# A recurrent cell and two local-attention layers on 8 cores: gate sums spread by DMA instead of by TensorE, biases added by VectorE, a new order of stages

## Chip, cores, metric

One Trainium2 chip, 8 NeuronCores, one launch. Every core runs the same program on its own 4 of the 32 sequences; nothing is exchanged. The metric is the device time of the slowest core in microseconds, lower is better.

## What is computed

Each sequence has 256 tokens of 128 features, float32 throughout. First comes an mLSTM block with 8 heads of 64:

```python
q, k, v = x @ Wq.T, (x @ Wk.T) / 8, x @ Wv.T           # 512 features each
i, f, o = exp(x @ Wi.T + bi), exp(x @ Wf.T + bf), sigmoid(x @ Wo.T + bo)
C_t = f_t * C_(t-1) + i_t * v_t k_t^T ;  n_t = f_t * n_(t-1) + i_t * k_t
h_t = C_t q_t / max(|n_t q_t|, 1) * o_t                # per head
out = layernorm(h) @ W_out.T
```

It is put between a normalisation in front and residual additions behind. Then two layers follow, each with token shift, a 128 to 1536 projection, l2-normalised and rotated q and k, attention in windows of 64 with one window of look-back, an output projection, and a gated GELU block (128 to 2x341 to 128), and at the end one more normalisation and addition.

The recurrence is not run step by step. With `cum` the running sum over time of the forget gate's logarithm (x @ Wf.T + bf), the weight of source s for target t is exp(cum_t - cum_s + i_s) where t >= s and 0 elsewhere. So a head is (decays * (k q^T)) applied to v: a matrix of 256 x 256 decays per head and sequence, of which the block of late sources and early targets is empty.

## The kernel before

Every core keeps its 4 sequences (`b0` to `b3`) in flight at once. The work is cut into stages (`heads_q`, `decays0`, `scores2`, ...), one per sequence and layer, and each engine walks its own list of stages. The list is the table `SLOTS` (L60 to L173): for each stage and engine a tuple with the slot of b0, b1, b2, b3, and `walk` sorts by slot. TensorE's results go to 8 PSUM banks; the string `BANKS` says which bank each use takes, in TensorE's order. A use waits until the bank's last reader is done.

The stages that the change touches, all in the first block:

- **Loads.** SyncE's queue issues x of b0 and b2 (L756), two slices of the mLSTM weights `mw`, k and v (L758), the biases (L759), `w_out_raw`, the rotary tables, then 3.1 MB of layer weights (L762 to L765). ScalarE's queue issues x of b1 (L1064), `cols` (L1065, gate weights and small columns), x of b3 (L1066), then slices q and o of `mw` (L1068).
- **Normalisation in front.** VectorE takes statistics (`x_stats`, L1128), GpSimd the inverse deviation (L869, L870), VectorE normalises (`x_norm`, L1134), TensorE turns the tile (`x_turn`, L472), ScalarE copies it to `nT` (L962). VectorE's order is: statistics of b1, of b3, of b2, then `x_norm` of b1, and the rest. TensorE's first stages are x_turn b1, heads_k b1, x_turn of b0, b3, b2, gates, heads_q b1.
- **Gates.** `gates` on TensorE (L491) gives 32 rows of input gates and 32 rows of forget gates for all four sequences. VectorE's scan makes `cum` (L1173), `gi` is i minus cum (L1176), and five more small operations (L1175 to L1180) split `cum` into three bfloat16 parts, `cum3`. `gi` is turned (L499) and becomes `src_bias` (L970), one column per head.
- **Decays.** TensorE spreads a row of `cum` over 128 partitions with a one-column selector `sel` as the stationary side (`spread_gates`, L534), two heads to a bank; ScalarE takes the exponential with `src_bias` as bias (L1003 for early sources and all 256 targets, L1004 for late sources and 128 targets) into `weights`; GpSimd masks the two diagonal blocks (L887). VectorE multiplies the decays by the scores (`weigh0`, L1191; `weigh1`, L1198).
- **Output gate.** TensorE makes x @ Wo.T (L521) and adds the bias with a second matmul, a matrix of ones by the three bfloat16 parts of the bias (L524). ScalarE takes the tanh of half of it out of PSUM (L986). The parts come from VectorE (`split_biases`, L1157 to L1160), and SyncE puts them in rows (L771).
- **Lent buffer.** `work[3]`, the decays' place of b3, first holds `w_out_raw` and the rotary tables, so the decays of b3 wait for `scale_weights`, `scale_tables` and `fold_biases`.
- **End.** The last stages on VectorE, in order: `mlp_down` of b2 (L1282), `final_stats` b2 (L1128), `final` of b3, `final` of b2 (L1134 and L1308, each two and two instructions). The last on TensorE are `mlp_down` b3 and b2 (L690).

Of the kernel before, what the change touches and what calls it, by code (L numbers as in the profile page):

```python
# [4 lines left out]
F32 = mybir.dt.float32  # L5
# [33 lines left out]
SPLIT = 3  # L39
NORM_SCALE = 256.0  # L40
BIAS_ROWS = 128
# [20 lines left out]
        "picks": (None, None, None, (  0,), None),  # L62
        "split_biases": (None, None, (  9,), None, (  0,)),
        "masks": (None, None, None, (  5,), None),
        "fold_biases": (( 15,), None, ( 13,), None, None),
        "scale_weights": (None, None, None, (  6,), None),
        "scale_tables": (None, None, None, (  8,), None),
    },
    MLSTM: {
        "x_turn": ((  2,   0,   4,   3), (  1,   0,   3,   2), None, None, None),  # L70
        "x_stats": (None, None, (  4,   0,   2,   1), (  3,   1,   4,   2), None),
        "heads_k": (( 10,   1,  41,   7), None, ( 12,  11,  33,  10), None, None),
        "x_norm": (None, None, (  6,   3,   7,   5), None, None),
        "heads_q": (( 11,   6,  48,  37), (  8,   4,  26,  20), None, None, None),
        "gates": ((  5,), None, (  8,), None, None),
        "gate_bias": ((  8,), (  5,), None, None, None),
        "decays0": (( 13,   9,  43,  30), (  9,   6,  23,  15), None, (  9,   7,  24,  17), None),
        "decays1": (( 17,  12,  55,  36), ( 10,   7,  36,  17), None, ( 11,  10,  29,  18), None),
        "heads_o": (( 19,  14,  67,  45), ( 13,  11,  40,  24), None, None, None),
        "heads_v": (( 23,  21,  71,  52), ( 14,  12,  44,  28), None, None, None),  # L80
# [9 lines left out]
        "head_stats": (None, None, ( 29,  28,  70,  61), ( 20,  15,  41,  36), None),  # L90
        "divide0": (None, None, None, ( 13,  12,  37,  30), None),
        "mlstm_project": (( 46,  40,  91,  83), None, ( 35,  30,  77,  66), ( 22,  19,  44,  39), None),
        "mlstm_residual": (None, None, ( 36,  32,  80,  71), ( 23,  21,  45,  42), None),
        "mlstm_out": (None, None, ( 39,  34,  82,  74), None, None),
        "divide1": (None, None, None, ( 16,  14,  38,  33), None),
# [170 lines left out]
def block_kernel(nc, x, mlstm_w, small, bias_rows, w_out_in, wqkv, wo, w1, w2, rotary, out):  # L266
    ctx = ExitStack()
    with ctx:
        def sb(name, shape, dt=F32):
# [166 lines left out]
        with nc.Block() as block:  # L436
# [369 lines left out]
            def _(pool):  # L806
# [17 lines left out]
                def selector(b, l):  # L824
                    link(g.memset(sel[:, :], 0.0))
                    for part in range(SPLIT):
                        ins = g.affine_select(out=sel[:, :], in_=sel[:, :], compare_op=ALU.not_equal, fill=1.0,
                                              base=-GR * part, pattern=[[-1, GR]], channel_multiplier=1)
                        if part < SPLIT - 1:
                            link(ins)  # L830
# [607 lines left out]
```

## Time and profile before

| | us |
|---|---|
| median of 3 runs (262.12 to 262.54) | 262.15 |
| the profiled execution | 261.97 |
| its span, slowest core (cores 257.7 to 259.9) | 259.9 |
| PE busy, 2442 matmuls | 240.3 |
| DVE busy / ACT busy / POOL busy | 180.1 / 179.4 / 149.5 |

PE is TensorE, DVE is VectorE, ACT is ScalarE, POOL is GpSimd, SPq and ACTq are the queues that issue DMAs. A float32 matmul is recorded as two. Matmuls overlap in the records, so their mean duration is more than what one adds to a chain of them; the chain that ended last gives the latter.

### The profile page before, as it was taken

To read this page: it belongs to the slowest core of one execution; us is meant where nothing else is said; L and a number is where in the kernel's file an instruction comes from. 1 tells how busy PE (TensorE), PEld (TensorE's weight loads), DVE (VectorE), ACT (ScalarE), POOL (GpSimd) and SP (SyncE) were. 2 spreads that over 40 slices of the span, in tenths; PEclk is the share of its full clock that TensorE was granted. 3 is DMA by queue.
4 is the path that set the end of the run, shared out by engine and by line. 5 is a ranking of instruction groups with operands and counts; after the bars stand their busy time and mean duration, and the time that the engine had idled before them with its cause. 6 is when DMAs were issued, how large, how long until landed. Compare 5 with 4: busy or idle time off the path is not lost.

```text
span 259.9 us, 6288 instructions; the slowest of 8 cores (257.7 to 259.9 us)
## 1 busy us (share of the span) xinstructions
PE 240.3 (92%) x2442; PEld 179.8 (69%) x2442; DVE 180.1 (69%) x400; ACT 179.4 (69%) x558; POOL 149.5 (58%) x160
## 2 busy tenths in 40 slices
PE   0299999999999999999998999999999999999991
PEld 0178745997565588855796776678775597898881
DVE  2419145867798978998896456987565987544685
ACT  1016865460968947998678998588998698897440
POOL 4350650365436998859978323998621998743222
PEclk9999999999999999999999999999999999999999
DMA  6992000000000000013011000030200001300011
GB/s 110 350 318 79 1 3 3 5 0 0 3 0 3 0 4 3 4 31 70 11 24 30 4 0 3 0 74 9 45 0 3 0 3 29 76 4 10 13 40 40
DMA packets 7733, 9.11 MB, mean 35 GB/s; under 512 B 3736, under 2 KB 5400, under 8 KB 7576
## 3 DMA queue, kind: packets, MB, share of 16 engines
q1 hardware_dynamic: 6984, 7.79, 11.4%
q10 hardware_dynamic: 720, 0.93, 1.0%
q8 instruction: 19, 0.31, 0.5%
q14 instruction: 10, 0.08, 0.1%
HBM read 5.57 MB, written 0.52 MB: 23 GB/s over the span
## 4 chain that ended last, share of the span: by engine, by line
PE 77%; ACT 14%; DVE 4%; DMA 3%; issue 1%; ACTq 0%; POOLq 0%; POOL 0%; DVEq 0%
PE bank L614 14%; PE bank L604 8%; ACT work L1048 7%; PE bank L509 6%; PE bank L521 6%; PE bank L624 4%; PE bank L646 4%; PE bank L656 4%; PE bank L576 3%; PE bank L550 3%; DMA x_in<-x 3%; PE bank L668 3%; PE bank L690 3%; PE bank L679 2%; PE bank L680 2%; ACT L1073 2%
## 5 line engine op out<-in xcount | busy, mean ns | idle before, releaser
L906 POOL TENSOR_TENSOR rotr<-prod 128x1024 f32<-128x1024 f32 x16 | 37.9, 2367 | 22.5 <-DVE prod L1251 21.3
L1048 ACT ACTIVATE work<-bank,nbias 128x128 f32<-128x128 f32 x128 | 45.6, 387 | 4.6 <-DVE nbias L1266 4.6
L614 PE MATMUL bank<-wqkv_sb,work 128*128 128x512 f32 x96 | 46.3, 607 | 0.5 <-ACT work L1017 0.4
L1251 DVE TENSOR_TENSOR prod<-bank,rot 128x1024 f32<-128x1024 f32 x32 | 38.5, 1213 | 8.2 <-ACT sqr L1025 7.4
L922 POOL TENSOR_TENSOR work<-work,rden 128x1024 f32<-128x1024 f32 x16 | 30.3, 1897 | 15.6 <-DVE rden L1278 15.6
L916 POOL TENSOR_TENSOR rotr<-rotr,rs 128x1024 f32<-128x1024 f32 x16 | 30.4, 1902 | 6.1 <-ACT rs L1032 5.1
L1048 ACT ACTIVATION_READ_ACCUMULATOR work<-bank,nbias 128x1 f32 x128 | 29.1, 228 | 0.0
L1266 DVE TENSOR_REDUCE nbias<-bank 128x4 f32<-128x512 f32 x32 | 21.3, 680 | 9.3 <-PE bank L646 9.2
L614 PEld LDWEIGHTS bank<-wqkv_sb,work 128*128 128x128 f32 x96 | 16.5, 189 | 15.1 <-issue 13.2
L1025 ACT ACTIVATE sqr<-bank 128x512 f32<-128x512 f32 x32 | 19.0, 605 | 6.3 <-PE bank L614 6.1
L869 POOL TENSOR_SCALAR veps<-stats 128x2 f32<-128x2 f32 x24 | 4.6, 193 | 31.2 <-DVE stats L1128 30.9
L1003 ACT ACTIVATE work<-bank,src_bias 128x256 f32<-128x256 f32 x32 | 15.9, 497 | 6.4 <-PE bank L534 6.4
L1257 DVE TENSOR_REDUCE ss<-sqr 128x16 f32<-128x1024 f32 x16 | 19.4, 1210 | 0.2
L870 POOL TENSOR_TENSOR rstd<-veps,minus_half 128x2 f32<-128x2 f32 x24 | 16.7, 697 | 2.0
L509 PE MATMUL bank<-nT,mw 128*128 128x256 f32 x64 | 16.8, 415 | 0.5 <-ACT nT L962 0.5
L624 PEld LDWEIGHTS bank<-ident,rotr 128*128 128x128 f32 x128 | 14.4, 141 | 4.0 <-issue 3.7
L656 PE MATMUL bank<-ident,work 128*128 128x128 f32 x128 | 16.8, 274 | 0.1
L646 PE MATMUL bank<-kT,qT 64*64 64x128 f32 (+1 forms) x512 | 16.8, 258 | 0.0
L624 PE MATMUL bank<-ident,rotr 128*128 128x128 f32 x128 | 16.8, 275 | 0.0
L887 POOL TENSOR_SCALAR_AFFINE_SELECT work<-work 128x512 f32<-128x512 f32 x16 | 9.7, 636 | 12.2 <-ACT work L1004 12.1
L656 PEld LDWEIGHTS bank<-ident,work 128*128 128x128 f32 x128 | 14.4, 141 | 3.0 <-issue 2.2
L472 PE MATMUL bank<-ident,th 128*128 128x128 f32 x24 | 5.3, 327 | 12.0 <-DVE th L1134 12.0
(139 smaller groups left out, 578.2 us busy)
## 6 DMA issues: line engine op xcount, KB each, us to landing
work<-v SPq DMA_DIRECT2D x16, 128.0 KB, 2.3
wqkv_sb<-wqkv_in SPq DMA_DIRECT2D x1, 1536.0 KB, 11.0
w_sb<-w_in SPq DMA_DIRECT2D x1, 684.0 KB, 13.2
mw<-mlstm_w_in SPq DMA_DIRECT2D x2, 256.0 KB, 8.2
mw<-mlstm_w_in ACTq DMA_DIRECT2D x2, 256.0 KB, 8.9
wo_sb<-wo_in SPq DMA_DIRECT2D x1, 512.0 KB, 12.2
out<-stream SPq DMA_DIRECT2D x8, 64.0 KB, 1.6
stream<-stream SPq DMA_DIRECT2D x8, 56.0 KB, 2.1
```

Source lines behind the costliest of these rows:

```text
L509: last = T.matmul(use.tile[:, e * SEQ:(e + 1) * SEQ], w[:, p2 * P:(p2 + 1) * P], nT[b][:, :], start=True, stop=True)
L604: last = T.matmul(use.tile[:, t * C:(t + 1) * C], hT[b, l][:, k, t * P:(t + 1) * P], w[:, k, :], start=(k == 0), stop=(k == 3))
L614: T.matmul(use.tile[:, :], sT[b][:, t * P:(t + 1) * P], wqkv_sb[:, l - 1, w * HD:(w + 1) * HD], start=True, stop=True))
L624: last = T.transpose(use.tile[:, k * P:(k + 1) * P], flat[:, k * P:(k + 1) * P], ident[:, :])
L646: last = T.matmul(outs[i][a:a + WINDOW, j, 0:n], q[:, t * P + a:t * P + a + WINDOW], k[:, at:at + n], start=False, stop=j == 3)
L656: last = T.transpose(use.tile[:, j * P:(j + 1) * P], probs[b][k][:, h, :], ident[:, :])
L906: g.tensor_tensor(rotr[j][:, :, :, :].rearrange("p w h (u e) -> p (w h) u e", u=2), first, second, ALU.add)\
L916: g.tensor_tensor(r, r, by, ALU.mult).then_inc(rot_ready[b].sem, 1)
L922: g.tensor_tensor(part, part, rsum[b][:, t, :].unsqueeze(2).broadcast_to([P, H, P]), ALU.mult)\
L1048: ins = A.activation(probs[b][t][:, h, :], use.tile[:, j * P:(j + 1) * P], ACT.Exp, bias=nbias[b][:, t, h:h + 1], accum_out=rsum[b][:, t, ...
L1251: V.tensor_tensor(prod[j][:, :, w, :, :], src, tab, ALU.mult).then_inc(use.free, 1)
L1266: V.tensor_reduce(nbias[b][:, t, i:H:2], wait_full(use)[:, :].rearrange("p (h t) -> p h t", h=4), axis=AXX, op=ALU.max, negate=True).then_ ...
```

## The change

The spreading of `cum` leaves TensorE. VectorE's scan result is stored to a DRAM tensor `cum_rows` (32 x 256), and for each sequence one DMA reads its 8 rows (8 KB) 128 times, once for every partition, into `work[b]`: 1 MB each. ScalarE makes the decays in place: first the block of late sources out of place (`later`), then, after a wait for its own instructions, the early sources over the sums. The bias of the output gate is a 128 x 512 tile, loaded by a DMA that reads one row 128 times; VectorE adds it on the way out of PSUM, and ScalarE takes one tanh of 128 x 1024 per sequence in SBUF. Layer weights are issued after the four spreads. Loads are in another order, and `SLOTS` and `BANKS` are new throughout.

```diff
-                        last = T.matmul(use.tile[:, :], nT[b][:, t * P:(t + 1) * P], w, start=True, stop=not gate)
-                        if gate:
-                            last = T.matmul(use.tile[:, :], ones_bf[:, :], bias3[:, 0:HD], start=False, stop=True)
-                        full(use, to_act, last)
-                def spread_gates(b, l, pairs):
...
-                            last = T.matmul(use.tile[:, e * SEQ:(e + 1) * SEQ],
-                                            sel[:, at:at + 1].broadcast_to([SPLIT * GR, P]), cum3[:, :],
-                                            start=True, stop=True)
+                        last = T.matmul(use.tile[:, :], nT[b][:, t * P:(t + 1) * P], w, start=True, stop=True)
+                        full(use, to_dve if gate else to_act, last)
...
             def _(sp):
-                for b in (0, 2):
-                    sp.dma_start(x_in[b][:, :, :], xv[b]).then_inc(x_loaded[b].sem, 16)
-                for j in (1, 2):
+                sp.dma_start(x_in[0][:, :, :], xv[0]).then_inc(x_loaded[0].sem, 16)
+                for j in (1, 0, 2):
                     sp.dma_start(mw[:, j, :], mlstm_w[:, j, :]).then_inc(mw_loaded[j], 16)
-                sp.dma_start(bias_n[:, :], bias_rows).then_inc(bias_loaded, 16)
+                sp.dma_start(gate_bias[:, :], bias_row.broadcast_to([P, HD])).then_inc(bias_loaded, 16)
                 sp.dma_start(w_out_raw, w_out_in).then_inc(raw_loaded, 16)
                 sp.dma_start(lent[:, tables_at:raw_end], rotary).then_inc(raw_loaded, 16)
-                sp.dma_start(wqkv_sb[:, :, :], wqkv).then_inc(layer_loaded, 16)
...
+                def store_cum(b, l):
+                    sp.wait_ge(cum_ready, 1)
+                    sp.dma_start(cum_rows, cum).then_inc(cum_stored, 16)
+
+                def spread(b, l):
+                    sp.wait_ge(cum_stored, 16)
+                    if b == SEQS - 1:
+                        sp.wait_ge(rot_tables_ready, 1)
+                        sp.wait_ge(w_out_scaled, 1)
+                        folded = made["out_bias"][0]
+                        sp.wait_ge(folded.full, folded.full_at)
+                    rows = cum_rows[b * H:(b + 1) * H, :].rearrange("h t -> (h t)").unsqueeze(0).broadcast_to([P, H * SEQ])
+                    sp.dma_start(work[b][:, 0:H * SEQ], rows).then_inc(cum_spread[b], 16)
+
+                def load_layers(b, l):
+                    sp.dma_start(wqkv_sb[:, :, :], wqkv).then_inc(layer_loaded, 16)
...
@@ scalar
+                    for use in made[b, l, "o"]:
+                        act.wait_ge(use.free, use.value)
+                    A.activation(th[b][:, :, :], th[b][:, :, :], ACT.Tanh, scale=0.5).then_inc(gate_ready[b].sem, 1)
...
+                def decays(b, l, half):
                     turned = made[0, l, "gate_bias"][0]
                     once.wait(turned.free, turned.value)
+                    act.wait_ge(cum_spread[b], 16)
+                    for h in range(4 * half, 4 * half + 4):
+                        at = b * H + h
+                        ins = A.activation(later[b][:, h, :], weights[b][:, h, P:SEQ], ACT.Exp, bias=src_bias[:, 1, at:at + 1])
+                    ins.then_inc(a_step.sem, 1)
+                    act.wait_ge(a_step.sem, a_step.next())
+                    for h in range(4 * half, 4 * half + 4):
+                        at = b * H + h
+                        ins = A.activation(weights[b][:, h, :], weights[b][:, h, :], ACT.Exp, bias=src_bias[:, 0, at:at + 1])
+                    ins.then_inc(decays_ready[b].sem, 1)
...
-                act.dma_start(x_in[1][:, :, :], xv[1]).then_inc(x_loaded[1].sem, 16)
+                for b in (1, 2, 3):
+                    act.dma_start(x_in[b][:, :, :], xv[b]).then_inc(x_loaded[b].sem, 16)
                 act.dma_start(cols[:, :], small).then_inc(gates_loaded, 16)
-                act.dma_start(x_in[3][:, :, :], xv[3]).then_inc(x_loaded[3].sem, 16)
-                for j in (0, 3):
-                    act.dma_start(mw[:, j, :], mlstm_w[:, j, :]).then_inc(mw_loaded[j], 16)
+                act.dma_start(mw[:, 3, :], mlstm_w[:, 3, :]).then_inc(mw_loaded[3], 16)
@@ vector
-                    link(V.tensor_copy(cum3[0:GR, :], cum))
                     V.scalar_tensor_tensor(gi, tile[0:GR, 0:SEQ], bi_c, cum, ALU.add, ALU.subtract).then_inc(use.free, 1)
-                    link(V.tensor_tensor(rest, cum, cum3[0:GR, :], ALU.subtract))
-                    link(V.tensor_copy(mid_bf[:, :], rest))
-                    V.tensor_copy(cum3[GR:2 * GR, :], rest)
-                    V.tensor_tensor(cum3[2 * GR:3 * GR, :], rest, mid_bf[:, :], ALU.subtract).then_inc(cum_ready.sem, 1)
...
+                def gate_sums(b, l):
+                    once.wait(bias_loaded, 16)
+                    for t, use in enumerate(made[b, l, "o"]):
+                        V.tensor_tensor(th[b][:, t, :], wait_full(use)[:, :], gate_bias[:, :], ALU.add).then_inc(use.free, 1)
```

The new order, where the prediction uses it (slots of `SLOTS` after):

- TensorE, first stages: x_turn b1, heads_k b1, x_turn b2, x_turn b0, heads_q b1, x_turn b3, gates, heads_k b3, heads_q b3, gate_bias, heads_k b0, heads_q b0, heads_o b3, heads_k b2, fold_biases, heads_o b0, heads_o b1, weights0 of b1 and b0, weights1 of b1 and b0, heads_v b0. Last stages: mlp_down of b3, b2, b0.
- VectorE, first: statistics of b0 and b1, x_norm b1, statistics b2, x_norm b2, x_norm b0, statistics b3, x_norm b3, gates. Last: mlp_down b0, final_stats b0, final of b3, b2, b0.
- SyncE, after the loads: store_cum, spread of b1, b0, b2, b3, load_layers, then the row moves of the layers.
- ScalarE: decays0 of b1 and b0, decays1 of b0 and b1, the gates of b0 and b1, heads_v of b0 and b1, both decays of b3, later those of b2.

## Rows read from the trace of the kernel before

**Rows 1.** The page: busy time, GB/s of all DMA in 40 slices of 6.5 us, the chain's shares.

```profile
PE 240.3 (92%) x2442; PEld 179.8 (69%) x2442; DVE 180.1 (69%) x400; ACT 179.4 (69%) x558; POOL 149.5 (58%) x160
...
GB/s 110 350 318 79 1 3 3 5 0 0 3 0 3 0 4 3 4 31 70 11 24 30 4 0 3 0 74 9 45 0 3 0 3 29 76 4 10 13 40 40
...
PE 77%; ACT 14%; DVE 4%; DMA 3%; issue 1%; ACTq 0%; POOLq 0%; POOL 0%; DVEq 0%
```

**Rows 2.** Chain that ended last in order of time: start, us, what.

```profile
12.16 3.78 PE bank L509 x8
15.94 1.24 PE bank L472 x6
17.18 1.87 PE bank L491 x8
19.05 3.65 PE bank L509 x16
...
26.94 0.88 PE bank L534 x8
...
28.67 0.21 PE bank L524
...
30.86 0.89 PE bank L705 x8
...
251.69 2.83 PE bank L690 x24
```

**Rows 3.** A stretch of 20 us: busy PE, PEld, DVE, ACT, POOL, then the granted clock.

```profile
140.00:160.00 20.00, 19.34 (x158) 14.67 (x152) 11.27 (x24) 19.23 (x68) 6.55 (x5) 1.00 0.04 8
```

**Rows 4.** Groups by line and shape: the matmuls that the change removes.

```profile
L534 PE MATMUL bank<-cum,sel 96*128 96x256 bf16 x32 | 4.7, 274 | 0.0
L524 PE MATMUL bank<-bias,ones_bf 128*128 128x512 bf16 x8 | 3.0, 379 | 0.0
```

**Rows 5.** Timeline of the start: start, us, operation, idle of its engine before it.

```profile
3.89 0.43 DVE L1128 BATCH_NORM_STATS2 stats<-x_in 128x6 f32<-128x256 f32 x1 [2.10 <-DMA x_in<-x]
...
4.69 0.71 POOL L870 TENSOR_TENSOR rstd<-veps,minus_half 128x2 f32<-128x2 f32 x1
...
9.62 0.76 DVE L1128 BATCH_NORM_STATS2 stats<-x_in 128x6 f32<-128x256 f32 x2 [5.29 <-DMA x_in<-x]
...
11.03 0.66 PE L472 MATMUL bank<-ident,th 128*128 128x128 f32 x2 [11.03 <-DVE th L1134]
```

**Rows 6.** DMA issues: KB each, median us from issue to landing.

```profile
work<-v SPq DMA_DIRECT2D x16, 128.0 KB, 2.3
...
mw<-mlstm_w_in SPq DMA_DIRECT2D x2, 256.0 KB, 8.2
```

**Rows 7.** One stretch of 1 us at the start; last columns: granted clock, DMA share, GB/s.

```profile
12.00:13.00 1.00, 0.84 (x2) 0.75 (x3) 0.60 (x2) 0.10 (x1) 0.92 (x3) 1.00 1.06 449
```

**Rows 8.** Timeline of ACT: exponentials of the first decays.

```profile
23.37 0.47 ACT L1003 ACTIVATE work<-bank,src_bias 128x256 f32<-128x256 f32 x1 [0.17 <-PE bank L534]
23.74 0.36 ACT L1004 ACTIVATE work<-bank,src_bias 128x128 f32<-128x128 f32 x1
23.99 0.47 ACT L1003 ACTIVATE work<-bank,src_bias 128x256 f32<-128x256 f32 x1
```

**Rows 9.** Groups by line and shape: an operation out of PSUM, masks, two of ScalarE.

```profile
L1191 DVE TENSOR_TENSOR work<-bank,work 128x512 f32<-128x512 f32 x16 | 10.2, 682 | 6.8 <-PE bank L550 6.5 <-POOL work L887 0.4
...
L887 POOL TENSOR_SCALAR_AFFINE_SELECT work<-work 128x512 f32<-128x512 f32 x16 | 9.7, 636 | 12.2 <-ACT work L1004 12.1
...
L1030 ACT ACTIVATE rs<-rs 128x16 f32<-128x16 f32 x16 | 3.5, 221 | 1.2 <-DVE rs L1260 1.0
...
L962 ACT ACTIVATE nT<-bank 128x256 f32<-128x256 f32 x4 | 1.5, 384 | 11.6 <-PE bank L472 11.6
```

**Rows 10.** Timeline of DVE at the end.

```profile
255.35 0.59 DVE L1134 TENSOR_SCALAR stream<-stream,stats,rstd 128x128 f32<-128x128 f32 x2
...
256.54 0.60 DVE L1134 TENSOR_SCALAR stream<-stream,stats,rstd 128x128 f32<-128x128 f32 x2
```

More of the change, by code:

```diff
@@ L61 @@
     "setup": {
[L62 to L67, printed above, removed]
+        "store_cum": (None, None, None, None, (  0,)),
+        "masks": (None, None, None, (  4,), None),
+        "scale_weights": (None, None, None, (  5,), None),
@@ L68 @@
+        "fold_biases": (( 14,), None, ( 14,), None, None),
+        "scale_tables": (None, None, None, (  7,), None),
+        "load_layers": (None, None, None, None, (  5,)),
     },
     MLSTM: {
[L70 to L80, printed above, removed]
[9 rows of a table removed]
@@ new lines @@
+        "x_stats": (None, None, (  0,   1,   3,   6), (  1,   0,   2,   3), None),
+        "heads_k": (( 10,   1,  13,   7), None, ( 12,  13,  11,   9), None, None),
+        "x_norm": (None, None, (  5,   2,   4,   7), None, None),
+        "heads_q": (( 11,   4,  40,   8), (  7,   4,  23,   5), None, None, None),
+        "gates": ((  6,), None, (  8,), None, None),
+        "gate_bias": ((  9,), (  6,), None, None, None),
+        "spread": (None, None, None, None, (  2,   1,   3,   4)),
+        "decays0": (None, (  9,   8,  22,  16), None, (  8,   6,  24,  12), None),
@@ L341, in block_kernel @@
         shifted = [t[:, :, D:D + C] for t in stream]
-        weights = [t[:, :].rearrange("p (h t) -> p h t", h=H) for t in work]
-        sums = prod[1][0:GR, :, :, :, :].rearrange("p u w h d -> p (u w h d)")[:, 0:3 * SEQ].rearrange("p (k t) -> p k t", k=3)
-        cum, gi, rest = (sums[:, k, :] for k in range(3))
+        weights = [t[:, 0:H * SEQ].rearrange("p (h t) -> p h t", h=H) for t in work]
+        later = [t[:, H * SEQ:H * DW].rearrange("p (h t) -> p h t", h=H) for t in work]
+        sums = prod[1][0:GR, :, :, :, :].rearrange("p u w h d -> p (u w h d)")[:, 0:2 * SEQ].rearrange("p (k t) -> p k t", k=2)
+        cum, gi = (sums[:, k, :] for k in range(2))
         hs = [t[:, :, :].rearrange("p a t -> p (a t)").rearrange("p (t n) -> p t n", t=NT) for t in qT]
@@ L821, in first_constants @@
                     diagonal(ident[:, :], P, 0).then_inc(ident_ready, 1)
-                    g.memset(bias3[:, :], 0.0).then_inc(rows_zeroed, 1)
[L824 to L830, printed above, removed]
-                    ins.then_inc(sel_ready, 1)
                 def masks(b, l):
@@ L881, in mask_decays @@
                 def mask_decays(b, l, a):
-                    use = made[b, l, f"decay{a // 2 + 1}"][0]
-                    pool.wait_ge(use.free, use.value)
-                    for t in range(NT):
-                        part = weights[b][:, a:a + 4, 0:P] if t == 0 else weights[b][:, a:a + 4, SEQ:DW]
+                    pool.wait_ge(decays_ready[b].sem, a // 4 + 1)
+                    for tile in (weights, later):
+                        part = tile[b][:, a:a + 4, 0:P]
                         g.affine_select(out=part, in_=part, compare_op=ALU.is_ge, fill=0.0, base=0,
@@ L1084, in _ @@
                     "heads_o": mlstm_gate,
-                    "decays0": lambda b, l: decays(b, l, (0, 1)),
-                    "decays1": lambda b, l: decays(b, l, (2, 3)),
+                    "decays0": lambda b, l: decays(b, l, 0),
+                    "decays1": lambda b, l: decays(b, l, 1),
                     "outputs0": lambda b, l: outputs_T(b, l, 0),
@@ L1207, in head_outputs @@
                     gate = th[b][:, t, 256 * g2:256 * g2 + 256].rearrange("p (h d) -> p h d", h=4)
+                    once.wait(gate_ready[b].sem, 1)
                     link(V.tensor_scalar(rd, src[:, :, D], -2.0, 2.0, ALU.mult, ALU.max))
```

155 lines of the change are left out of this document (55 added, 100 removed), and 129 rows, old and new, of the table SLOTS.

## The prediction, made before the change was run

> **What bounds the kernel.** The page comes first: PE is busy 240.3 us, no other engine over 181, and the chain that ended last is PE for 77% [rows 1]. Then the chain in order of time [rows 2]. PE starts at 11.03 [rows 5], and its last `mlp_down` ends at 251.69 + 2.83 = 254.5 [rows 2]; in these 243.5 us it is idle for about 3. So TensorE sets the time from 11 to 254.5, and three things can move it: when PE starts, how much it has to do, and what follows its last matmul. ACT carries 14% of the chain [rows 1], in stretches such as 140 to 160, where ACT is busy 19.23 of 20 us and PE 19.34 [rows 3]: both are full there, so a new order can make either the limit.
>
> **Work taken from PE.** The 32 spreading matmuls and the 8 bias matmuls go. By busy time they are 4.7 + 3.0 = 7.7 us [rows 4]. What one adds to the chain is less: 8 spreading ones took 0.88 us there, 0.11 each, 3.5 in all, and one bias matmul added 0.21, 1.7 in all [rows 2]. PE runs without a pause around these rows, so the chain decides, and 5.2 is the lower end, 7.7 the upper. Single spreads between other work start less smoothly, so I take 4.0 + 1.7 = **5.7 us**. The Trainium skill, "Trainium Kernel Development and Optimization", section Performance Expectations, calls matmul busy time a bad metric, because matmuls are pipelined; by busy time the sum would come out 2.0 us lower.
>
> **PE's start.** VectorE's statistics of b1 ran at 3.89, as soon as its x had landed. Those of b3 stood next in the queue and waited until 9.62 for their load [rows 5]; `x_norm` of b1 was behind them, and PE began at 11.03. After the change only the statistics of b0 and b1 stand ahead of `x_norm` b1, and each of the two loads is the first of its queue. Say both are there at 3.9. The statistics end at 4.7 (0.76 for two); GpSimd's inverse was ready at 4.69 + 0.71 = 5.4 for statistics that ended at 4.3, 1.1 later [rows 5]; so 5.8, x_norm 0.6, and x_turn b1 starts at 6.4. From x_turn to heads_k it took 12.16 - 11.03 = 1.1 [rows 2, 5], so heads_k b1 could start at 7.5. But it needs slice k of `mw`, which was third on SPq and landed 8.2 us after its issue at about 1.7 (median of two, [rows 6]), near 9.9. It is second now and issued 0.5 earlier, so 9.4 is the late end. I take 8.5, about the middle: less stands ahead of it, but DMA moved only 110 GB/s in these 6.5 us [rows 1]. Against 12.16 that wins **3.7 us**, ends 2.8 and 4.7. The first 8 matmuls of L509 took 3.78 us, where 16 later ones took 3.65 [rows 2]: PE starts at half its later pace, although the granted clock reads 1.00 there, the 2.4 GHz level [rows 7]. I count this as paid once in both kernels; if the pause ahead of heads_k prolongs it over heads_q b1, 1.8 are lost again. Slices q and o stand third on SPq and fifth on ACTq and are wanted at 13 and later: 0, covered by heads_k and the x_turns, and their delay in full without those.
>
> **The decays' way through DRAM.** heads_k b1 ends at 12.3; three x_turns 1.24, heads_q b1 1.8 and gates 1.87 [rows 2] make it 17.2, the scan 17.9. The five operations of the split are gone. For the store the nearest row is the 128 KB move with 2.3 us [rows 6]: 20.2. A spread moves 1 MB. The trace has no read of one row 128 times. Its rates with much in the queue are 449 GB/s [rows 7] and 350 over a slice, its slow end 110 [rows 1]; the spreads are few and large, so I take 350, T = 3 us each plus 2 for issue and receipt. b1 has landed at 25, b0 at 28, b2 at 31, b3 at 34 (fold_biases, for which it waits, is done at about 30). One head's two exponentials take 23.99 - 23.37 = 0.62 [rows 8], a half of the heads 2.7 with the added wait, its masks 2 x 0.64 [rows 9]. ScalarE does decays0 b1, decays0 b0, decays1 b0, decays1 b1: the last is masked at 28 + 3 x 2.7 + 1.3 = 37.4. On PE five heads_k or heads_q (9.1), three heads_o (5.4), fold_biases (1.8) and gate_bias (0.2) lie between gates and weights0 b1 [rows 2], which starts at 33.7 and ends near 34.7. VectorE needs 2 x 0.68 for each pair out of PSUM [rows 9] and has four pairs ahead of weights1 b1: 40.1. So 2.7 us are to spare, and the path costs **0**. Its cover is 16 us of projections on PE; without them PE would wait for the store, a spread and a half of decays, some 10 us.
>
> The decays now read SBUF. The exponentials of 256 and 128 elements took 0.47 and 0.36 [rows 8], 0.86 us per 1000 elements. Without it, an operation out of PSUM has 384 - 220 = 164 ns left and one out of SBUF 221 - 14 = 207 [rows 9]: 43 ns more, 64 times, 0.7 us per sequence, inside the 2.7.
>
> **Other edits.** VectorE gains 8 additions out of PSUM, 5.4 us [rows 9], and loses some 2.3 of small operations; it is at 69% [rows 1], so 0, hidden by PE. Four tanh replace eight on ScalarE: 0. The bias tile, 256 KB ahead of `w_out_raw`, is 0.7 us at 350 GB/s and is wanted only when w_out is scaled: 0. The 3.1 MB of layer weights go out at about 31 and have landed by 45 at that rate; query0 b1 wants them at about 65: 0, and that cover is 20 us. No row move stands behind them on SPq before 65.
>
> **The end.** The last matmuls are now those of `mlp_down` b0, and VectorE has its addition and statistics and then final of b3, b2 and b0. Before there were two finals there, the first at 255.35, the second at 256.54 [rows 10]. One more is **+1.1 us** (0.59 + 0.5 without the gap).
>
> **The order beyond that.** PE idles about 3 us in its middle now. It can win these or double them: -3 to +4; 0 taken, as no row prefers a side.
>
> Sum: 261.97 (the profiled execution: span 259.9 and 2.1 around it) - 5.7 - 3.7 + 1.1 = 253.7. The median of the runs is 0.18 above that execution: **253.9 us**.
>
> **Rivals.**
> A, a smaller gain: slice k lands at 9.4 (+0.9) and the slow first stretch covers heads_q b1 too (+1.8): 256.6. For it: loads were slow just then [rows 1]. Against it: less is ahead of the slice.
> B, the spreads are somewhat slow, T = 6, half the rate. b0's is the second, so above T = 4.3 the last half of b1 is late by 2 us for each us of T: 253.9 + 3.4 = 257.3. Against it: the slices of 350 and 318 GB/s [rows 1]. The Trainium skill, "DMA: Bandwidth & Descriptors", section Bandwidth, lists 6.15 us for a transfer of 1 MB; by that figure for T the sum would be 257.6.
> C, the spreads are very slow, as 16 DMA engines read the same 8 KB. b3's is the fourth, and weights0 b3 stands 17 us of PE behind weights0 b1, so above T = 6.1 each us costs 4. The gain of 8.3 is used up at T = 8.2, 128 GB/s. At the 110 GB/s of the first slice [rows 1] T is 9.5 and the loss 13.6: 267.5, slower. For it: such a rate occurred. Against it: it ended when much was queued.
> D, other waits fill the place of the removed matmuls, because VectorE and ScalarE are as full as PE in places [rows 3]: 253.9 + 5.7 = 259.6.
> E, the new order also removes PE's idle time: 250.9.
>
> **How the numbers follow.** Forecast (251.5 to 255.5) 0.52; A 0.17; B 0.11; C 0.06; D 0.07; E 0.07. The range takes the forecast, A and most of B: 251.2 to 258.0. About 0.2%, 0.5 us, can be told from no change. Slower comes from C and a little of D (0.06), the same from their edges (0.01), faster is the rest, 0.93.
>
> **What would show it.** Right: PE's first heads_k near 8.5; no L534 and L524 in the chain; PE full until its last matmul near 245.5; three finals behind it; ScalarE's first exponential near 25, with spreads 3 us apart. Wrong: PE waiting for weighed decays between 33 and 50 (B, C); ScalarE or VectorE in the chain for clearly more than their 14% and 4% (D); heads_k later than 10 (A).

## The result and the profile after

| | us |
|---|---|
| median of the kernel after (4 runs, 251.12 to 252.91) | 252.54 |
| median of the kernel before, same chip (3 runs, 262.12 to 262.54) | 262.15 |
| ratio, 95% interval | 0.962, 0.957 to 0.967 |
| the profiled execution; its span on core 0, the slowest | 251.12; 249.1 |

Faster by 9.6 us by these medians (9.8 by the ratio of the larger group below), inside the range and 1.4 below the predicted 253.9. Runs in the chip's slower state (284.96 us for the kernel before here, and one run each of g2_weights_early and l_split_start_tail below) are left out of the medians. The page of the kernel after, with the lines that answer to [rows 1]; the GB/s line has slices of 6.2 us:

```profile
PE 230.5 (93%) x2402; PEld 176.6 (71%) x2402; DVE 180.0 (72%) x398; ACT 178.6 (72%) x552; POOL 148.3 (60%) x155
...
GB/s 95 306 22 118 320 96 312 348 9 0 3 21 3 33 13 4 0 3 17 59 13 22 3 0 42 4 37 52 0 1 0 45 31 26 13 14 11 3 18 67
...
PE 88%; ACT 4%; DMA 3%; DVE 2%; issue 1%; SPq 0%; DVEq 0%
```

PE's share of the chain grew from 77% to 88% while its busy time fell by 9.8 us, and ACT's fell from 14% to 4%. That second change was not predicted. It is one execution: in another one of the same kernel, c0_after, the slowest core's chain is 79% PE, 8% ACT and 6% DMA. The GB/s line shows three slices of over 300 between 25 and 50 us that [rows 1] has not: the spreads, then the layer weights.

The start on core 0, from the timeline (start, us, operation, idle of its engine before it), against [rows 5]:

```profile
4.12 0.88 DVE L1097 BATCH_NORM_STATS2 stats<-x_in 128x6 f32<-128x256 f32 x2 [2.47 <-DMA x_in<-x]
...
6.94 0.66 PE L465 MATMUL bank<-ident,th 128*128 128x128 f32 x2 [6.94 <-DVE th L1103]
...
9.07 1.19 PE L502 MATMUL bank<-nT,mw 128*128 128x256 f32 x2 [1.48 <-DMA mw<-mlstm_w_in]
```

heads_k b1 (L502) starts at 9.07 and not at 12.16 [rows 2]: 3.1 earlier, where 3.7 was predicted. What holds it last is slice k of `mw`, which landed at 8.94. On cores 1, 3 and 5 it starts at 8.06, 7.96 and 7.20.

ScalarE at the first decays of the same core, against [rows 8]:

```profile
27.34 1.28 ACT L970 ACTIVATE work<-work,src_bias 128x128 f32<-128x128 f32 x4 [1.33 <-DMA work<-cum_rows]
28.65 1.71 ACT L975 ACTIVATE work<-work,src_bias 128x256 f32<-128x256 f32 x4
30.51 1.28 ACT L970 ACTIVATE work<-work,src_bias 128x128 f32<-128x128 f32 x4 [0.15 <-DMA work<-cum_rows]
```

The sums of b1 are there at 27.3, those of b0 at 30.4. The store was issued at 18.58 and the first spread at 20.10, so the store is as predicted (20.2); the first spread took 7.2 us where 5 had been taken, the second came 3.1 after it (T = 3 taken). The last half of b1 is masked at 40.6, not 37.4. The cores differ: on 1, 2, 5 and 6 the first exponential runs at 22.8 to 23.9 and waits for no sums; on the others it waits, and on cores 7 and 4 the second sums come 3.3 and 3.7 after the first.

The exponentials themselves, on core 1, where they run without a wait in between:

```profile
27.96 1.71 ACT L975 ACTIVATE work<-work,src_bias 128x256 f32<-128x256 f32 x4
29.57 1.26 ACT L970 ACTIVATE work<-work,src_bias 128x128 f32<-128x128 f32 x4
```

Four exponentials of 256 elements out of SBUF take 1.61 us in a row, 0.40 each; out of PSUM the next instruction started 0.35 after one of them (23.99 to 24.34 on ScalarE before). A half of the decays takes 2.9 us, with its wait.

The chain of core 0 in order of time (start, us, what) shows the thing that nothing had announced:

```profile
48.36 0.08 PE bank L557 x3
48.44 1.62 issue
50.06 0.27 PE bank L557
```

TensorE stands still for 1.62 us within `heads_out3`, in a row of like matmuls, and the profile names no releaser ("issue"). It is so on cores 0, 3, 4 and 7 (1.62, 1.64, 1.02, 1.49 us), whose spans are 248.1 to 249.1; cores 1, 2, 5 and 6 have no such stop over 0.45 us and spans of 244.6 to 245.5.

The last matmul ends at 238.59 + 4.29 = 242.9 on core 0, and VectorE has its queue behind it, against [rows 10]:

```profile
242.92 0.42 DVE L1244 TENSOR_TENSOR stream<-bank,stream 128x256 f32<-128x256 f32 x1 [0.24 <-PE bank L665]
...
243.72 0.59 DVE L1103 TENSOR_SCALAR stream<-stream,stats,rstd 128x128 f32<-128x128 f32 x2
...
246.43 0.49 DVE L1270 TENSOR_TENSOR stream<-stream,x_in 128x128 f32<-128x128 f32 x2
```

From heads_k b1 to the last matmul it was 242.3 us before (12.16 to 254.5; core 5 has 242.2). After, it is 233.8 on core 0 and 230.7 on core 1, which has no stop. The removed work was to give 5.7. So the order gives some 5.9 more on a core without a stop. Core 0 gives 3.1 of that back: stage by stage it falls behind core 1 by 1.15 between heads_k and gates (1.01 to 2.16) and by 1.85 at the stop (2.15 to 4.00), and by 0.1 in all the rest.

### The profile page after: what moved, and what is told of

It is laid out like the page before. It is cut to its first block, busy times and chain, and to the rows that moved or that the text cites. A ratio compares the mean times of both kernels' runs of the same rounds, so it can differ in the third digit from the quotient of the medians.

```text
span 249.1 us, 6203 instructions; the slowest of 8 cores (244.6 to 249.1 us)
## 1 busy us (share of the span) xinstructions
PE 230.5 (93%) x2402; PEld 176.6 (71%) x2402; DVE 180.0 (72%) x398; ACT 178.6 (72%) x552; POOL 148.3 (60%) x155
## 4 chain that ended last, share of the span: by engine, by line
PE 88%; ACT 4%; DMA 3%; DVE 2%; issue 1%; SPq 0%; DVEq 0%
PE bank L589 17%; PE bank L579 8%; PE bank L502 7%; PE bank L631 6%; PE bank L511 6%; PE bank L621 5%; PE bank L599 4%; PE bank L665 4%; PE bank L654 4%; PE bank L655 4%; PE bank L551 3%; PE bank L643 3%; PE bank L525 3%; DMA mw<-mlstm_w_in 3%; ACT work L1018 2%; PE bank L613 2%
## 5 line engine op out<-in xcount | busy, mean ns | idle before, releaser
L897 POOL TENSOR_TENSOR work<-work,rden 128x1024 f32<-128x1024 f32 x16 | 30.2, 1898 | 20.9 <-DVE rden L1240 20.8
L891 POOL TENSOR_TENSOR rotr<-rotr,rs 128x1024 f32<-128x1024 f32 x16 | 30.3, 1904 | 2.3 <-ACT rs L1002 1.6
L1018 ACT ACTIVATION_READ_ACCUMULATOR work<-bank,nbias 128x1 f32 x128 | 29.9, 234 | 0.0
L502 PE MATMUL bank<-nT,mw 128*128 128x256 f32 x64 | 17.3, 423 | 1.5 <-DMA mw<-mlstm_w_in 1.5
L502 PEld LDWEIGHTS bank<-nT,mw 128*128 128x128 f32 x64 | 13.2, 214 | 4.6 <-issue 2.7
L579 PE MATMUL bank<-wo_sb,qT 128*128 128x128 f32 x128 | 16.1, 279 | 0.0
```

The costliest lines, as they stand in the source:

```text
L502: last = T.matmul(use.tile[:, e * SEQ:(e + 1) * SEQ], w[:, p2 * P:(p2 + 1) * P], nT[b][:, :], start=True, stop=True)
L579: last = T.matmul(use.tile[:, t * C:(t + 1) * C], hT[b, l][:, k, t * P:(t + 1) * P], w[:, k, :], start=(k == 0), stop=(k == 3))
L891: g.tensor_tensor(r, r, by, ALU.mult).then_inc(rot_ready[b].sem, 1)
L897: g.tensor_tensor(part, part, rsum[b][:, t, :].unsqueeze(2).broadcast_to([P, H, P]), ALU.mult)\
L1018: ins = A.activation(probs[b][t][:, h, :], use.tile[:, j * P:(j + 1) * P], ACT.Exp, bias=nbias[b][:, t, h:h + 1], accum_out=rsum[b][:, t, ...
```

## Experiments

Three groups of four kernels, each beside the kernel before on its chip. Differences between groups are taken from the ratios to before, times 262.6 us.

| kernel | median, us | ratio (95% interval) |
|---|---|---|
| c0_after: after, unchanged | 253.11 | 0.9626 (0.9608 to 0.9644) |
| c1_pe_work_back | 255.72 | 0.9724 (0.9712 to 0.9737) |
| c2_old_stats | 257.93 | 0.9799 (0.9764 to 0.9835) |
| c3_short_tail | 254.45 | 0.9680 (0.9659 to 0.9701) |
| g_weights_split | 249.38 | 0.9507 (0.9491 to 0.9524) |
| g2_weights_early | 256.05 | 0.9786 (0.9753 to 0.9820) |
| h_before_new_start | 260.19 | 0.9923 (0.9900 to 0.9947) |
| e3_old_order | 273.36 | 1.0419 (1.0372 to 1.0465) |
| i_split_work_back | 254.55 | 0.9695 (0.9672 to 0.9717) |
| j_split_old_stats | 254.66 | 0.9694 (0.9665 to 0.9723) |
| k_split_b2_first | 255.85 | 0.9740 (0.9714 to 0.9767) |
| l_split_start_tail | 252.32 | 0.9610 (0.9585 to 0.9635) |

### The price of TensorE's work, first try

> The kernel after, unchanged, as the reference for the other runs of this chip: 252.5 us, within 0.8 either way, 0.962 of the kernel before.

> The kernel after with the removed TensorE work put back as matmuls whose results are overwritten (32 of 96x256 ahead of heads_o's and heads_v's own matmuls in their banks, 8 of 128x512 in heads_o), so the spreads' DMA way and the new order stay. Theory 1 (TensorE was and is the bound, and removed work is worth its chain durations): 5.7 us more than the kernel after, 258.2. Theory 2 (the removed matmuls had lain in slack, and the gain came from the start and the order): under 2 us more, 252.5 to 254.5.

```diff
                         use = claim((b, l, "o" if gate else "v"))
+                        once.wait(masks_ready, 1)
+                        for e in range(2):
+                            T.matmul(use.tile[:, e * SEQ:(e + 1) * SEQ], ident_bf[0:96, :],
+                                     band[0:96, :].unsqueeze(1).broadcast_to([96, 2, P]), start=True, stop=True)
+                        if gate:
+                            T.matmul(use.tile[:, :], ident_bf[:, :],
+                                     band[:, :].unsqueeze(1).broadcast_to([P, 4, P]), start=True, stop=True)
```

Measured +2.6, near theory 2. The cores say otherwise. On core 1, which has no stop here or in c0_after, heads_k to the last matmul is 236.6 us against 230.8: +5.8. On the cores with the largest spans the stop shrank: 0.60 to 0.68 us on cores 0, 3, 4 and 6, where c0_after has 1.17 to 2.21 on cores 0, 2, 4, 6 and 7. A median of the slowest core mixed two things. So the stop had to be understood first.

### What the stop is

Two stretches of 4 us of the kernel after: core 0 around its stop (first fence), core 1 at the same place in its work, as it is 2.15 us ahead (second fence). Queue, kind: packets, MB, share of 16 engines.

```profile
q1 hardware_dynamic: 351, 1.31, 80.8%
q8 instruction: 1, 0.02, 1.6%
```

```profile
DMA packets 4, 0.02 MB, mean 4 GB/s; under 512 B 3, under 2 KB 3, under 8 KB 3
```

On core 0 (46 to 50 us, first fence) the layer weights run until 51, and a packet of the instruction queue, 16 KB, starts at 47.8 only. The same packet starts on core 1 at 43.1, that is 45.3 in core 0's time, within 1 us of the end of its layer weights; at 44 to 48 (second fence) nothing is left of them, and TensorE does not stop. The layer weights are late on core 0 because they stand behind the spread of b3, which waits on SyncE for GpSimd's `scale_tables` (L840), and that for the masks of the first decays. So they are issued 7.5 us after the first exponential on every core: at 33.7 to 34.9 on the cores with a stop, at 30.3 to 31.5 on those without.

The packet and the stop go together on every core. In the kernel after and c0_after, nine cores stop for 1.0 us or more; on each a packet of this queue starts at 46.4 to 47.9, and TensorE goes on 2.3 to 2.6 us after it (core 0: 47.8 and 50.06; core 7 of c0_after, with the longest stop: 47.7 and 50.14). On the other seven the packet starts at 43.1 to 44.7. The profile calls the queue "instruction" and does not say for which engine.

> The kernel after, but only wqkv of the layer weights is loaded at once (issued before the spread of b3), and the other three (1.6 MB) wait until the first block's projection of b1 has left its bank, near 57. The trace of after shows on its slow cores that TensorE stands idle 1.0 to 2.2 us at 48 to 50 while the data queue fills the DMA engines, and that the 16 KB packet of TensorE's instruction queue starts at 47.8 on core 0 and at 43.1 on core 1, whose loads were done by 44. Theory 1 (the layer weights hold up TensorE's instruction fetch): no idle of TensorE over 0.5 us near 48 on any core, and 1.5 to 2.5 us less than the kernel after, 250.6 to 251.6. Theory 2 (the fetch is late for another reason): the idle stays, within 0.5 us of 253.1.

```diff
-        "load_layers": (None, None, None, None, (  5,)),
+        "load_layers": (None, None, None, None, (3.5,)),
+        "load_rest": (None, None, None, None, (4.5,)),
...
+                def load_rest(b, l):
+                    use = made[1, MLSTM, "project"][0]
+                    sp.wait_ge(use.free, use.value)
+                    sp.dma_start(wo_sb[:, :, :, :], wo).then_inc(rest_loaded, 16)
...
```

Measured 249.4, 3.1 us below after by the ratios: more than theory 1 expected. No core has an idle of TensorE over 0.45 us between 18 and 127. Its slowest core (3), a stretch of 20 us: busy PE, PEld, DVE, ACT, POOL, granted clock, DMA share, GB/s:

```profile
40.00:60.00 20.00, 20.00 (x304) 17.19 (x303) 18.01 (x62) 17.09 (x43) 11.91 (x24) 1.00 0.18 61
```

The spans of its cores are 245.1 to 247.1, and this is the fastest kernel of the study. That the transfers of the layer weights cause the stop is shown. That it is TensorE's instructions that they hold up rests on the times of the packets, here at 42.4 to 44.6 on all eight cores, and on "issue", not on an edit that moves the instruction packets alone.

The stop can bring a second loss. On core 7 of c0_after it lasted 2.21 us; stretches of 2 us behind it:

```profile
48.00:50.00 2.00, 0.00 (x0) 0.00 (x0) 1.14 (x7) 0.83 (x3) 1.89 (x2) 1.00 0.94 379
50.00:52.00 2.00, 1.86 (x29) 1.66 (x31) 0.60 (x4) 0.00 (x0) 0.00 (x0) 0.68 0.10 40
52.00:54.00 2.00, 2.00 (x14) 1.57 (x12) 1.97 (x7) 0.00 (x0) 1.28 (x3) 0.50 0.03 8
```

The granted clock falls to 0.50, the 1.2 GHz level. The 16 matmuls of L525 that follow take 3.33 us of the chain there and 1.93 on core 0 of the kernel after, whose stop of 1.62 left the clock at 1.00. This core has the largest span of that run, 250.8.

> The kernel after with all layer weights issued behind the first loads, as before the change, ahead of the store and the spreads. Theory 1 (the stop near 48 comes from the layer weights' transfers at 38 to 50): it is gone, 1 to 2 us less than after, 251 to 252, unless the early loads delay slices of mw or the first spread; the first exponential then stays near 27. Theory 2 (the loads were moved for a reason: 3.1 MB ahead of the spreads keep the queues full beyond 20 us): the first exponential comes 2 us or more later than 27.3 and the time is 254 or more.

```diff
-        "load_layers": (None, None, None, None, (  5,)),
+        "load_layers": (None, None, None, None, ( -1,)),
```

Theory 2: 0.9786, 4.2 us over c0_after. The stop in `heads_out3` is gone from all eight cores, and another took its place. SyncE's queue and ScalarE on core 2:

```profile
16.94 0.34 SPq L737 DMA_DIRECT2D cum_rows<-prod  x1
25.24 1.29 SPq L749 DMA_DIRECT2D work<-cum_rows  x3
...
34.39 1.28 ACT L970 ACTIVATE work<-work,src_bias 128x128 f32<-128x128 f32 x4 [10.03 <-DMA work<-cum_rows]
```

The 32 KB of the store, a transfer of 1.5 us with the queue empty, came back after 8.3, since 3.1 MB stood ahead of it. TensorE then waited 5.0 us for the weighed decays. So that the weights go behind the spreads is what makes the change work at all; before, with the sums on TensorE, no small transfer had depended on an empty queue there.

### The price of the work, without the stop

> The kernel with the split layer weights (249.4) with the removed TensorE work put back as before (32 matmuls of 96x256 and 8 of 128x512, overwritten). In the first run of this kind the cores without a stop at 48 took 5.9 us more from heads_k to the last matmul, but the median only 2.6. Theory 1 (the removed work is worth its full length and only the stop hid it): 5.3 to 6.0 us more than 249.4, 254.7 to 255.4. Theory 2 (half of it had lain in slack): 2 to 3.5 us more, 251.5 to 253.

The same insertion as in c1_pe_work_back. The ratios give +4.9, the medians 5.2: just under theory 1's range and far from theory 2's. From heads_k to the last matmul it is 237.5 (core 5) against 231.9 (core 3 of g_weights_split), 5.7; in the mean of all eight cores it is 236.9 against 231.9, 5.0. The difference that the first try missed was hidden in the stop. By busy time the inserted matmuls are 6.1 + 3.0 = 9.1 us, more than the 7.7 of those removed [rows 4], so they are a close stand-in and not the same work:

```profile
L515 PE MATMUL bank<-band,ident_bf 96*128 96x256 bf16 x32 | 6.1, 272 | 0.0
...
L518 PE MATMUL bank<-band,ident_bf 128*128 128x512 bf16 x8 | 3.0, 379 | 0.0
```

### The start

> The kernel after with VectorE's statistics in the order of before (b1, b3, b2, then x_norm b1), so that x_norm b1 waits for three tiles again; the loads stay as they are after. Theory 1 (a later start of TensorE is passed on to the end one to one): heads_k b1 starts 2.5 to 3.5 us later than 9.1, and the time is 2.5 to 3.5 us more, 255 to 256. Theory 2 (waits further on, for the spread sums that land at 27, absorb a later start): under 1 us more.

> The kernel with the split layer weights and VectorE's statistics in the old order. The same edit on the kernel after cost 4.8 us. Theory 1 (the start is passed on one to one, and what was over 3.5 us came from stops and the lower clock that the layer weights brought): 3.0 to 4.0 us more than 249.4, 252.4 to 253.4. Theory 2 (a late start costs more by itself, because the gates and so the spreads come late too): 4.5 us or more, 254 or more.

```diff
-        "x_stats": (None, None, (  0,   1,   3,   6), (  1,   0,   2,   3), None),
+        "x_stats": (None, None, (2.5, 0.5, 1.7, 1.5), (  1,   0,   2,   3), None),
```

c2 costs 4.5 us, j 4.9 by the ratios (4.8 and 5.3 by the medians); both size expectations were too low. VectorE on core 1 of j:

```profile
3.42 0.43 DVE L1104 BATCH_NORM_STATS2 stats<-x_in 128x6 f32<-128x256 f32 x1 [1.77 <-DMA x_in<-x]
11.81 0.76 DVE L1104 BATCH_NORM_STATS2 stats<-x_in 128x6 f32<-128x256 f32 x2 [7.96 <-DMA x_in<-x]
```

With the loads of after, x of b3 comes at 11.8 and not at 9.6 [rows 5], so the old order of statistics now waits longer. heads_k started at 14.36 against 8.92 on core 3 of g_weights_split, 5.4 later, and the last matmul ended at 246.4 against 240.8, 5.7 later: the start is passed on one to one, as theory 1 had it, and what failed was the size of the delay.

> The kernel before with nothing but the new start: statistics, x_norm and x_turn in the new order and x of b2, b3 and slice q of mw on the other queues. Theory 1 (the start is a part of its own, passed on one to one): heads_k b1 near 9 instead of 12.2, and 3.1 us less than before, 259.9 of 263.1. Theory 2 (the decays or the gates of before are late next, so that the earlier start is lost): within 1 us of before.

```diff
-        "x_turn": ((  2,   0,   4,   3), (  1,   0,   3,   2), None, None, None),
-        "x_stats": (None, None, (  4,   0,   2,   1), (  3,   1,   4,   2), None),
+        "x_turn": ((  2.5,   0,   2,   3), (  2,   0,   1,   3), None, None, None),
+        "x_stats": (None, None, (-1,   0,   4.2,   5.5), (0.5,   0,   2,   3), None),
...
-                for j in (1, 2):
+                for j in (1, 0, 2):
...
```

Measured -2.0 by the ratio (-2.4 by the medians), between the two theories. PE's first stages on core 0:

```profile
7.74 3.78 PE L509 MATMUL bank<-nT,mw 128*128 128x256 f32 x8 [0.47 <-ACT nT L961]
11.32 1.06 PE L472 MATMUL bank<-ident,th 128*128 128x128 f32 x4
13.28 0.69 PE L472 MATMUL bank<-ident,th 128*128 128x128 f32 x2 [0.90 <-DVE th L1132]
13.89 3.40 PE L491 MATMUL bank<-nT,cols 128*64 128x256 f32 x8
17.22 3.72 PE L509 MATMUL bank<-nT,mw 128*128 128x256 f32 x16
```

heads_k came 4.4 earlier than in [rows 2], but in the old order all four x_turns and the gates stand ahead of heads_q b1. PE waited for x of b3, the gates took 3.3 us instead of 1.87, and heads_q b1 began only 1.8 earlier (17.22 against 18.98); the last matmul ended 1.8 earlier, at 252.7. The new order fills that place with heads_q b1, which needs b1 alone.

The eight cores show what is passed on. From heads_q b1 to the last matmul it is 235.5 to 235.8 us on every core of the kernel before and on cores 0, 1, 2, 5 and 7 of this one. So whatever heads_q b1 gains arrives in full: on cores 1 to 7 it starts at 15.2 to 15.7, where the late cores of before had 18.4 to 19.0. Core 0 alone is at 17.22. On cores 3, 4 and 6 TensorE stops near 25 us for 0.97, 0.56 and 0.87 us (L521, "issue"), and from heads_q b1 on they take 236.3 to 236.9. What that stop is stays open. So 2.0 is the start less what core 0 and these stops take back; cores 1, 2, 5 and 7 have spans of 256.4 to 256.7, 3.2 under the slowest of before.

> The kernel with the split layer weights, and slice k of mw issued ahead of x of b0, statistics of b1 ahead of those of b0, and the final stage of b1 ahead of the addition of b3. Theory 1 (heads_k waits for slice k, the start is passed on one to one, and the end is VectorE's queue): heads_k b1 at 7.2 to 8.0 on every core instead of 7.2 to 8.9, and 0.4 to 1.0 us less than 249.4, 248.4 to 249.0. Theory 2 (TensorE's first stretch is set by x of b2 and b0, which come later so): no gain, within 0.3 us or slower.

```diff
-        "x_stats": (None, None, (  0,   1,   3,   6), ...
+        "x_stats": (None, None, (  1,   0,   3,   6), ...
...
-                sp.dma_start(x_in[0][:, :, :], xv[0]).then_inc(x_loaded[0].sem, 16)
+                sp.dma_start(mw[:, 1, :], mlstm_w[:, 1, :]).then_inc(mw_loaded[1], 16)
+                sp.dma_start(x_in[0][:, :, :], xv[0]).then_inc(x_loaded[0].sem, 16)
...
-        "final": (None, None, (237, 229, 236, 235), ...
+        "final": (None, None, (237, 227.5, 236, 235), ...
```

A miss: 2.7 us over g_weights_split. The 256 KB of slice k ahead of the first tiles held up x of b1, though that is the first of ScalarE's queue: on core 6 its statistics ran at 8.19, and x_turn b1 at 10.56 instead of 6.1. The wait for the slice is gone and a longer one stands in its place. What the tail's edit gave can't be told from this run; it was 6.3 us from the last matmul to the end of the span in both (core 6 here, core 3 there).

### The sums' way through DRAM

> The kernel with the split layer weights and the spread of b2 ahead of those of b1 and b0, which so land some 3 us later. Theory 1 (the sums' way through DRAM has used up its slack, as VectorE's weigh1 of b1 follows the mask by nothing): 2.5 us or more over 249.4, first exponential near 30.5, TensorE idle near 40. Theory 2 (the prediction's slack of 2.7 us is there): under 0.8 us more.

```diff
-        "spread": (None, None, None, None, (  2,   1,   3,   4)),
+        "spread": (None, None, None, None, (  2,   1, 0.5,   4)),
```

Measured +6.1: theory 1, and more. On core 5 the first exponential ran at 30.61 (26.75 on core 3 of g_weights_split), the first of b0 at 35.93 (30.77). TensorE's waits there (us in total, times, longest):

```profile
PE bank L538 <- DVE work L1159: 1.6, 1, 1.6
PE bank L513 <- DVE work L1159: 1.6, 1, 1.6
PE bank L538 <- ACT v L961: 1.5, 1, 1.5
```

So the way has no slack. In c0_after, with nothing moved, cores 0, 2 and 4 already stand still for 0.78, 0.66 and 0.95 us at `weights2` (L536), for ScalarE's v, which stands behind the decays in its queue. Nor are the spreads always 3 us apart: where ScalarE waits for both of the first two, the second comes 3.8 to 4.8 us after the first in c0_after (cores 0, 2, 6 and 7) and 3.7 to 4.0 in g_weights_split (cores 0, 3 and 4). On core 7 of c0_after the chain that ended last runs through the spread itself; from the page of that run, the slowest core:

```profile
PE 79%; ACT 8%; DMA 6%; DVE 3%; issue 2%; POOL 0%; SPq 0%; DVEq 0%; ACTq 0%; POOLq 0%
```

### The order

> All operations of the kernel after (sums by DMA, bias by VectorE) and its start, but behind the start the order of stages of before on every engine, with the spreads put where the decays of each sequence stood. Theory 1 (the order of after gives what the sum of the prediction left over, 2.8 us, and covers the spreads' way): 3 us or more over the kernel after, 256 or more, with TensorE idle at 27 to 45. Theory 2 (the order beyond the start gives nothing): within 1 us of the kernel after.

```diff
-        "heads_q": (( 11,   4,  40,   8), (  7,   4,  23,   5), None, None, None),
+        "heads_q": (( 11,   6,  48,  37), (5.5,   4,  26,  20), None, None, None),
...
```

273.4, 20.8 us over after. The run doesn't price the order of after by itself: TensorE waits where before it did not (core 2, us in total, times, longest), and the clock fell to a mean of 0.969 on that core.

```profile
PE bank L525 <- DVE work L1152: 3.4, 1, 3.4
PE bank L476 <- DVE stream L1103: 2.1, 1, 2.1
PE bank L613 <- ACT kT L1011: 2.1, 1, 2.1
PE bank L511 <- DVE th L1146: 1.6, 1, 1.6
```

It shows that the DMA way needs the new order: in the old one the decays of b1 are wanted before the spreads can deliver. A better price comes from two other kernels with like work on TensorE and the new start, h_before_new_start (old order) and i_split_work_back (new order, layer weights split): 0.0228 of 262.6, **6.0 us**. It prices the order with all that goes with it: the tail of after, which costs 0.9 of it (5.4 us behind the last matmul in h, 6.3 in i), the decays and the bias made in the new way, and the start, which in the old order reaches the slowest core only in part. From heads_k to the last matmul, on the four cores of h without a stop and with gates of 1.9 us, it is 242.4 in the mean, and 236.9 on the eight of i: 5.5. Busy time and chain of the two, h first, from their pages:

```profile
PE 242.0 (94%) x2439; PEld 180.3 (70%) x2442; DVE 180.4 (70%) x400; ACT 179.4 (70%) x558; POOL 149.4 (58%) x160
PE 76%; ACT 14%; DVE 4%; DMA 4%; issue 1%; POOL 0%; ACTq 0%; POOLq 0%; DVEq 0%
...
PE 235.9 (93%) x2442; PEld 180.3 (71%) x2442; DVE 179.9 (71%) x398; ACT 179.2 (71%) x552; POOL 147.9 (59%) x155
PE 89%; ACT 4%; DMA 3%; DVE 2%; issue 0%; SPq 0%; DVEq 0%
```

With 2442 matmuls each (three records of h are missing), PE's busy time is 6.1 less, 1.5 of it in the gates of h's core 0 (L491: 3.4 us, 1.9 in i). And ACT's share of the chain goes with the order: 14% in h as before, 4% in i as in the kernel after, 20% in e3_old_order, which has the operations of after in the old order.

### The tail

> The kernel after with mlp_down b0 ahead of mlp_down b3 and b2 on TensorE and the final operations of b0 ahead of those of b3 and b2, so that two final stages instead of three follow the last matmul on VectorE. Theory 1 (the third final stage behind the last matmul is what the tail grew by): 0.8 to 1.1 us less, 251.5. Theory 2 (TensorE waits for ScalarE's GELU of b0 and gives it back): within 0.3 us of the kernel after.

```diff
-        "final": (None, None, (237, 229, 236, 235), ...
-        "mlp_down": ((230, 224, 229, 228), None, (233, 219, 230, 228), None, None),
+        "final": (None, None, (229.7, 229, 236, 235), ...
+        "mlp_down": ((227.5, 224, 229, 228), None, (227.5, 219, 230, 228), None, None),
```

A miss: 1.4 us more. Behind the last matmul it is 7.1 to 7.2 us on every core, where c0_after has 6.3. TensorE waited 0.82 for the last product of `mlp_up` of b0 ahead of its last 36 matmuls, and VectorE took its additions later: the last of them ran at 241.71 on core 4, 1.8 behind the last matmul. In the kernel after VectorE has idled for only 0.2 us from 240.12 to the end, so behind the last matmuls stands a full queue of VectorE, and swapping its members wins nothing.

## Why the prediction came out as it did

As differences of ratios times 262.6, the way from before to after: the new start -2.0 (h), the order with the tail and the new way of the decays -6.0 (h to i), TensorE's removed work -4.9 (i to g_weights_split), the layer weights where the change has them +3.1 (g_weights_split to c0_after); together -9.8. Each carries some 0.5 to 0.9 of uncertainty from its intervals, and each is the worth of its edit at that point of the way: the old statistics alone cost 4.5 and 4.9 in the new order, the new start won 2.0 in the old one.

- **Work taken from PE, -5.7: right.** 4.9 by the ratios, 5.0 in the mean of the cores and 5.7 on the slowest, near the lower end of 5.2 by the chain and far from the 7.7 of busy time. "Trainium Kernel Development and Optimization", section Performance Expectations, in the Trainium skill calls matmul busy time a bad metric for how close a kernel is to its roofline, because matmuls are pipelined. The trace agrees that it is no price either: it read 9.1 us for inserted work that cost 4.9 to 5.7.
- **PE's start, -3.7: the place right, the size somewhat high.** heads_k came 3.1 earlier on the slowest core, held by the slice as foreseen. Taken alone in the old order only 2.0 of it arrive. The step took heads_k's start for the start of PE's steady march, and that is heads_q b1: 235.5 to 235.8 us from there to the last matmul, in before and in h, where no stop falls in.
- **The decays' way, 0: right for most cores, but its slack was mis-sized.** The store was right. The spreads came 3.1 us apart on core 0 as taken (T = 3), but 3.3 to 4.8 on other cores that waited for them, still below the 6.15 that the prediction cites for 1 MB. The first spread's 7.2 us instead of 5, and 2.9 per half of the decays instead of 2.7, ate the 2.7 us of slack. The 2.7 per half was a slip by the prediction's own figures: four heads of 0.62 and eight times 43 ns make 2.8, without the wait. k_split_b2_first shows no slack left, and in c0_after three cores pay 0.7 to 1.0.
- **Other edits, the layer weights at 0: this step failed.** It asked who waits for the weights and found 20 us of cover, which is so. It had them issued at 31 and landed by 45; on core 0 they were issued at 34.9 and done at 51, because the spread of b3 waited for `scale_tables`, where the prediction named fold_biases. And it did not ask what else uses the DMA engines then. The runs showed +3.1: TensorE's stop, on some cores with a lowered clock behind it.
- **The end, +1.1: right**, 6.2 us behind the last matmul instead of 5.4, +0.8; e3_old_order, with the end of before, has 5.4 again on six of its eight cores.
- **The order beyond that, 0 with ends -3 to +4: this step failed too**, beyond its own end. It counted only PE's visible 3 us of idle time as what an order can win. But before, ACT carried 14% of the chain with PE's row nearly full [rows 1, 3], and the win came out of PE's busy time (242.0 in h, 235.9 in i), not out of its idle time. ACT's share falls from 14% to 4% with the order. The chain's shares were the row to see room in: 10 points of 260 us are 26 us in which the end had hung on ScalarE, so a win of 6 was possible; they do not give its size. That matmuls paced by ScalarE read as busy, and that ScalarE's stretches are where the 6 us come from, is argued from these shares; no run isolated them.

So 252.5 against 253.9 is near partly by luck: two missed terms of opposite sign, -6 and +3. Of the rivals, E had named the order's gain, with too little (3 us); C fell, as no first pair of spreads in the kernel after or c0_after was more than 4.8 apart; B, which begins to cost at T = 4.3, was touched in c0_after, on cores 0, 2 and 6 (4.2 to 4.8); D fell with i_split_work_back; A's late slice came half true on core 0 (8.94, between 8.5 and 9.4), its slow heads_q b1 hardly (2.1 us instead of 1.8).

## What to carry to other kernels

Where one engine fills its row, read the share of the others in the chain before calling an order neutral. Before a bulk load is moved, ask not only who waits for it but who shares the DMA engines with it: small stores whose receipt something waits for, and the instruction packets. When cores run the same program with different spans, find the first point at which their stages drift apart: here that gave the start (2.15 us) and the stop (1.85) at once, where the medians blurred them.

## What the hardware showed that was not expected

- A TensorE stop of 1.0 to 2.2 us with no releaser, on cores where 16 KB of the instruction queue started while the data queue held 81% of the engines over 4 us; TensorE went on 2.3 to 2.6 us after that packet's start. On the cores where the packet came at 43.1 to 44.7 the same program had no stop over 0.3 us.
- Behind an idle of 2.21 us the granted clock went to 0.68 and 0.50, and behind one of 1.94 (core 2 of c3_short_tail) to 0.71 and 0.50; behind one of 1.62, and one of 1.79 (core 6 of c3_short_tail), it stayed at 1.00.
- The exponentials read from SBUF were recorded with 497 ns (256 elements) and 394 (128), those from PSUM before with 497 and 395. The records hide the difference and the starts show it: 0.40 us apart out of SBUF and 0.35 out of PSUM, for 256 elements. "VectorE: DVE Perf Modes", section The TRN2 errata, in the Trainium skill lists for ScalarE 52 cycles more out of SBUF; the estimate from that is 43 ns at its 1.2 GHz, the same size that the prediction had worked out from rows, and the starts agree with it.
- One row of 8 KB read 128 times gave 1 MB in 3.1 us, 338 GB/s, at the fastest when it followed another (up to 4.8 us in c0_after); the first of the row landed 7.2 us after its issue.
